# Three of every eight normalized tiles kept in SBUF between two graph convolutions

### Which function is being tuned?

```python
def gcn_conv(x, edge_index, W, b):          # with self-loops
    h = x @ W
    ...
    dis = jnp.where(deg > 0, jax.lax.rsqrt(deg), 0.0)
    norm = dis[src] * dis[dst]
    out = jax.ops.segment_sum(h[src] * norm[:, None], dst, num_segments=n)
    return out + b

h = jax.nn.relu(gcn_conv(x, edge_index, W1, b1))
out = gcn_conv(h, edge_index, W2, b2)
...
x = _layernorm(x + attention_layer(x, ...), axis=-1)   # these rows are x3
x = _layernorm(x + out, axis=-1)
```

### What was edited?

Tiles t with t mod 8 in (1, 4, 7), 29 of the 79, have their x3 written to one SBUF tensor of 29 x 512 numbers a partition that lives from the attention stage to the end. They are neither stored in `node_conv1` nor loaded in `node_conv2`. For them the second bias is added by VectorE in e4, one tile for each of the first 29 edge tiles; GpSimd adds it for the others as before. To make room, `node_conv1` applies its ReLU in place (z also serves as gz, so that z is overwritten only once its store is done), e4 writes the low parts over the gathered rows (so that the next gather into a buffer waits for the sums instead of the low parts), and the attention stage loads the weight that it splits into the kept tensor's space.

```diff
 SPLIT_AT = 14
-def edge_sums(nc, g, tag, rows, out, comp=None, by_degree=False, normed=True, in_order=False, then=()):
+def edge_sums(nc, g, tag, rows, out, comp=None, by_degree=False, normed=True, in_order=False, then=(), kept_bias=None):
...
             stats, mv = sb("stats", [P, S, 6]), sb("mv", [P, S, 2])
             std, rstd, shift, rdis = (sb(n, [P, S]) for n in ("std", "rstd", "shift", "rdis"))
         else:
-            x_hi, x_lo = ([sb(f"{n}{s}", [P, D], F32R) for s in range(S)] for n in ("x_hi", "x_lo"))
+            x_hi = [sb(f"x_hi{s}", [P, D], F32R) for s in range(S)]
+            x_lo = [part[:, :].bitcast(F32R) for part in x]
         got, stored = [sem(f"got{s}") for s in range(S)], [sem(f"stored{s}") for s in range(S)]
         measured, var_ready, std_ready = sem("measured"), sem("var_ready"), sem("std_ready")
         inverted, coef_ready, m_ready, masks_ready = sem("inverted"), sem("coef_ready"), sem("m_ready"), sem("masks_ready")
         half_summed, half_emptied = ([sem(f"{n}{c}") for c in range(2)] for n in ("summed", "emptied"))
         summed, emptied, scaled = half_summed[1], half_emptied[1], sem("scaled")
         high, low = sem("high"), sem("low")
+        if kept_bias is not None:
+            b_row, bias_in = sb("b_row", [P, D]), sem("bias_in")
         weights = Weights(nc, ctx, then) if then else None
         block = ctx.enter_context(nc.Block())
...
             def gather(i, s):
                 t = i * S + s
                 if i >= 1:
-                    pool.wait_ge(m_ready if normed else low, t - S + 1)
+                    pool.wait_ge(m_ready if normed else summed, t - S + 1)
                 nc.gpsimd.indirect_dma_start(x[s][:, :], None, rows, bass.IndirectOffsetOnAxis(g.src_row[:, 1, t:t + 1], 0),
                                              bounds_check=last_row, oob_is_err=False).then_inc(got[s], 16)
...
             def lows(i, s):
                 dve.wait_ge(high, i * S + s + 1)
-                nc.vector.tensor_tensor(x_lo[s][:, :], x[s][:, :], x_hi[s][:, :].bitcast(F32), ALU.subtract).then_inc(low, 1)
+                nc.vector.tensor_tensor(x_lo[s], x[s][:, :], x_hi[s][:, :].bitcast(F32), ALU.subtract).then_inc(low, 1)
             def masks(i, s):
                 t = i * S + s
...
                 nc.vector.tensor_scalar(shift[:, s:s + 1], mv[:, s, 0:1], r[:, s:s + 1], -1.0,
                                         ALU.mult, ALU.mult).then_inc(coef_ready, 1)
+            def add_bias(i, s):
+                t = i * S + s
+                if t == 0:
+                    dve.wait_ge(bias_in, 16)
+                if t < NKEPT:
+                    nc.vector.tensor_tensor(g.x3_kept[:, t, :], g.x3_kept[:, t, :], b_row[:, :], ALU.add)
+
             def split(i, s):
                 if weights and i * S + s == SPLIT_AT + 8:
                     weights.lows(dve)
             skewed(dve, ET, [(2, coefs), (0, measure), (0, aggregate), (-4, masks), (0, split)] if normed else
-                   [(0, lows), (-4, masks), (0, split)], S, ahead=4, peel=ET // S)
+                   [(0, lows), (-4, masks), (0, split)] + ([] if kept_bias is None else [(0, add_bias)]), S, ahead=4, peel=ET // S)
         @block.scalar
         def _(act):
...
             def load_weights(i, s):
                 if weights and i * S + s == 0:
                     sp.wait_ge(got[2], 16)
+                    if kept_bias is not None:
+                        sp.dma_start(b_row[:, :], bias_rows(kept_bias)).then_inc(bias_in, 16)
                     weights.load(sp)
             skewed(sp, ET, [(0, load_weights), (0, store)], S, peel=ET // S)
...
         ps = [ctx.enter_context(nc.psum_tensor(f"ea_ps{s}", [P, D], F32)) for s in range(K)]
         loaded, stored = [sem(f"loaded{s}") for s in range(K)], [sem(f"stored{s}") for s in range(K)]
         added, o_row, bias_in = [sem(f"added{s}") for s in range(K)], sb("o_row", [P, D]), sem("bias_in")
-        weights = Weights(nc, ctx, then)
+        weights = Weights(nc, ctx, then, full=[g.x3_kept[:, 0:KC, :]])
         weighed, masks_ready, y_done, high, low = sem("weighed"), sem("masks_ready"), sem("y_done"), sem("high"), sem("low")
         summed, emptied, s_high, s_low = sem("summed"), sem("emptied"), sem("s_high"), sem("s_low")
         block = ctx.enter_context(nc.Block())
...
 G4 = 4
 NG = -(-NT // G4)
 S8, B4 = 8, 4
+KEPT = (1, 4, 7)
+PASSED = (0, 2, 3, 5, 6)
+NKEPT = sum(len(range(s, NT, S8)) for s in KEPT)
+
+
+def kept_row(g, i, s):
+
+    return g.x3_kept[:, bass.ds(i * len(KEPT) + KEPT.index(s), 1), :].rearrange("p a n -> p (a n)")
 def bias_rows(src, n=D):
...
         sb = lambda n, s, d=F32: ctx.enter_context(nc.sbuf_tensor(f"n3_{n}", s, d))
         sem = lambda n: nc.alloc_semaphore(f"n3_{n}")
         _, _, w_hi, w_lo = split[0]
-        xb, x3, v, z, gz = ([sb(f"{n}{s}", [P, D]) for s in range(S)] for n in ("x", "x3", "v", "z", "gz"))
+        xb, v, z = ([sb(f"{n}{s}", [P, D]) for s in range(S)] for n in ("x", "v", "z"))
+        x3 = {s: sb(f"x3{s}", [P, D]) for s in PASSED}
+        x3_at = lambda i, s: kept_row(g, i, s) if s in KEPT else x3[s][:, :]
         vT_hi, vT_lo = ([sb(f"{n}{s}", [P, KC, P], F32R) for s in range(2)] for n in ("vT_hi", "vT_lo"))
         b_row, o_row = sb("b_row", [P, D]), sb("o_row", [P, D])
         idx, alone = sb("idx", [P, S], I32), sb("alone", [P, NT])
...
             def store_x3(i, s):
                 t = i * S + s
+                if s in KEPT:
+                    return
                 n = tile_rows(t)
                 sp.wait_ge(x3_ready, t + 1)
                 sp.dma_start(x3_out[bass.ds(t * P, n), :], x3[s][0:n, :]).then_inc(x3_stored[s], 16)
...
                 t = i * S + s
                 n = tile_rows(t)
                 sp.wait_ge(g_ready, t + 1)
-                sp.dma_start(g_out[bass.ds(t * P, n), :], gz[s][0:n, :]).then_inc(g_stored[s], 16)
+                sp.dma_start(g_out[bass.ds(t * P, n), :], z[s][0:n, :]).then_inc(g_stored[s], 16)
             skewed(sp, NT, [(-2, load), (5, store_x3), (11, store_g)], S, ahead=2, peel=3)
+            for s in PASSED:
+                sp.wait_ge(x3_stored[s], 16 * len(range(s, NT, S)))
             for s in range(S):
-                sp.wait_ge(x3_stored[s], 16 * len(range(s, NT, S)))
                 sp.wait_ge(g_stored[s], 16 * len(range(s, NT, S)))
         @block.gpsimd
...
             def apply(i, s):
                 t = i * S + s
                 act.wait_ge(coef_ready, t + 1)
-                if later(i):
+                if later(i) and s in PASSED:
                     act.wait_ge(x3_stored[s], i * 16)
                     act.wait_ge(v_ready, t - S + 1)
-                nc.scalar.activation(x3[s][:, :], xb[s][:, :], ACT.Identity, bias=shift[:, s:s + 1],
+                if s in KEPT:
+                    hold(act, coef_ready, t + 1, act_held)
+                nc.scalar.activation(x3_at(i, s), xb[s][:, :], ACT.Identity, bias=shift[:, s:s + 1],
                                      scale=rstd[:, s:s + 1]).then_inc(x3_ready, 1)
                 act.wait_ge(x3_ready, t + 1)
                 if later(i):
                     act.wait_ge(turned, t - S + 1)
-                nc.scalar.activation(v[s][:, :], x3[s][:, :], ACT.Copy, scale=g.dis[:, bass.ds(t, 1)]).then_inc(v_ready, 1)
+                if s in KEPT:
+                    hold(act, x3_ready, t + 1, act_held)
+                nc.scalar.activation(v[s][:, :], x3_at(i, s), ACT.Copy, scale=g.dis[:, bass.ds(t, 1)]).then_inc(v_ready, 1)
             def highs(i, s):
                 t = i * S + s
...
             def relu(i, s):
                 t = i * S + s
-                act.wait_ge(z_ready, t + 1)
-                if later(i):
-                    hold(act, g_stored[s], i * 16, act_held)
-
-                nc.scalar.activation(gz[s][:, :], z[s][:, :], ACT.Relu, scale=g.dis[:, bass.ds(t, 1)]).then_inc(g_ready, 1)
+                hold(act, z_ready, t + 1, act_held)
+                nc.scalar.activation(z[s][:, :], z[s][:, :], ACT.Relu, scale=g.dis[:, bass.ds(t, 1)]).then_inc(g_ready, 1)
             skewed(act, NT, [(7, highs), (10, relu), (4, apply), (2, root)], S, peel=3)
...
                 t = i * S + s
                 dve.wait_ge(z_done, t + 1)
                 if later(i):
-                    dve.wait_ge(g_ready, t - S + 1)
+                    dve.wait_ge(g_stored[s], i * 16)
                 nc.vector.scalar_tensor_tensor(z[s][:, :], ps[s % B][:, :], g.dis[:, bass.ds(t, 1)], b_row[:, :],
                                                ALU.mult, ALU.add).then_inc(z_ready, 1)
...
         sb = lambda n, s, d=F32: ctx.enter_context(nc.sbuf_tensor(f"n4_{n}", s, d))
         sem = lambda n: nc.alloc_semaphore(f"n4_{n}")
         _, _, w_hi, w_lo = split[0]
-        x3, v, pre, y = ([sb(f"{n}{s}", [P, D]) for s in range(S)] for n in ("x3", "v", "pre", "y"))
+        v, pre, y = ([sb(f"{n}{s}", [P, D]) for s in range(S)] for n in ("v", "pre", "y"))
```

(17 more changed lines are left out.)

### What did one profiled run look like?

The page is one execution under the profiler, slowest core; times in us unless marked ns, Lnnn a source line. Parts: engine busy times, 40 slices in busy tenths (PEclk is TensorE's granted clock), DMA queues, the critical chain, the costliest instruction groups (busy, mean ns, idle before and its releaser), DMA issues. The chain is left out here.

```text
span 2393.7 us, 38512 instructions
## 1 busy us (share of the span) xinstructions
PE 2072.8 (87%) x10309; PEld 1684.4 (70%) x10309; DVE 1657.8 (69%) x4601; ACT 1123.9 (47%) x2262; POOL 1217.3 (51%) x929
## 2 busy tenths in 40 slices
PE   5869996739999998959999996995779998869998
PEld 4747774627777777748888875885667776658876
DVE  5937775647888888646555556776788886647877
ACT  1546665725556565431111101234777776734444
POOL 1537536475667777322222202666344443658886
PEclk9979998968999999979999997998989999989999
DMA  1023327986888889453222214776799997989998
GB/s 36 10 89 113 104 83 188 230 176 149 196 199 210 212 204 221 101 208 110 87 87 88 83 49 111 180 170 177 257 257 295 294 293 213 312 229 322 322 319 242
DMA packets 235913, 432.44 MB, mean 181 GB/s; under 512 B 40601, under 2 KB 43018, under 8 KB 235554
## 3 DMA queue, kind: packets, MB, share of 16 engines
q0 software_dynamic: 80064, 165.05, 34.3%
q1 hardware_dynamic: 155746, 266.16, 31.6%
HBM read 266.33 MB, written 167.22 MB: 181 GB/s over the span
## 5 line engine op out<-in xcount | busy, mean ns | idle before, releaser
L1496 POOL DMA_INDIRECT n_v<-x_sums,n_idx x79 | 127.5, 1614 | 180.6 <-DVE n_idx L1575 173.0
L740 ACT ACTIVATE el_xT_hi<-el_psT 128x512 fp32r<-128x512 f32 x80 | 43.5, 596 | 306.6 <-PE el_psT L723 306.6
L686 POOL DMA_INDIRECT el_xs<-x,el_idx x40 | 40.8, 1020 | 286.9 <-DVE el_idx L752 283.8
L1241 POOL DMA_INDIRECT nm_u<-x_sums,nm_idx x79 | 123.7, 1566 | 116.8 <-issue 61.7
L1229 POOL DMA_INDIRECT nm_x<-messages,nm_idx x79 | 129.6, 1641 | 86.0 <-DMA nm_x<-in_x_dram 68.0
L1671 POOL DMA_INDIRECT n_v<-conv_sums,n_idx x79 | 123.5, 1563 | 55.9 <-DMA n_v<-conv_hidden 30.2
L1676 POOL TENSOR_TENSOR n_x<-n_x,n_b_row 128x512 f32<-128x512 f32 x79 | 138.7, 1770 | 0.0
L1283 PE MATMUL nm_ps<-w_hi,nm_hT_hi 128*128 128x512 f32 x316 | 130.4, 413 | 8.3 <-DVE nm_hT_lo L1389 8.2
L990 POOL DMA_INDIRECT ea_sums<-x,src_row x40 | 71.6, 1789 | 125.8 <-DVE ea_sums L1038 125.8
L1283 PE MATMUL nm_ps<-w_lo,nm_hT_hi 128*128 128x512 f32 x316 | 127.1, 402 | 0.0
L1283 PE MATMUL nm_ps<-w_hi,nm_hT_lo 128*128 128x512 f32 x316 | 126.8, 401 | 0.0
(11 more groups left out here) (361 smaller groups left out, 6738.6 us busy)
## 6 DMA issues: line engine op xcount, KB each, us to landing
x_sums<-e_sums SPq DMA_DIRECT2D x80, 256.0 KB, 4.5
nm_x<-in_x_dram SPq DMA_DIRECT2D x78, 256.0 KB, 3.5
x<-nm_y SPq DMA_DIRECT2D x78, 256.0 KB, 6.9
x_attended<-nm_y SPq DMA_DIRECT2D x78, 256.0 KB, 7.5
n_x<-x_attended SPq DMA_DIRECT2D x78, 256.0 KB, 4.7
x<-n_x SPq DMA_DIRECT2D x78, 256.0 KB, 4.3
conv_hidden<-n_gz SPq DMA_DIRECT2D x78, 256.0 KB, 4.5
n_v<-conv_hidden SPq DMA_DIRECT2D x78, 256.0 KB, 7.5
```

Of the source, the lines that this page charges most:

```text
L1241: nc.gpsimd.indirect_dma_start(u[r][:, :], None, comp_b, bass.IndirectOffsetOnAxis(idx[:, 1, h, r:r + 1], 0), bounds_check=last_sum, compu ...
L1496: nc.gpsimd.indirect_dma_start(v[s][:, :], None, comp_b, bass.IndirectOffsetOnAxis(idx[:, s:s + 1], 0), bounds_check=last_sum, compute_op= ...
```

### What were the times without the change?

| | |
|---|---|
| median of three runs | 2383.34 us |
| profiled execution: time, span | 2395.62 us, 2393.7 us |
| mean granted TensorE clock | 0.943 |
| busy: TensorE, VectorE, ScalarE, GpSimd | 2072.8, 1657.8, 1123.9, 1217.3 us |
| DMA | 432.44 MB, mean 181 GB/s |
| `node_conv1`, about | 1725 to 2020 us of the span |
| `edge_sums` e4, about | 2020 to 2110 us |
| `node_conv2`, about | 2110 to 2394 us |

### What was predicted before the run?

Transfers were taken to bound the first convolution, TensorE the second, and VectorE to nearly fill the edge sums. 2383 - 15 (first convolution) - 3 (second) + 6 (edge sums) = 2371 us, range 2357 to 2386.

### What happened to the run time?

The kernel now needs 0.8% more time.

The changed kernel took 2409.68 us (median of 20 runs, 2398.04 to 2423.67), the kernel before 2395.42 us in 20 runs of its own (2380.14 to 2429.78; its three first runs had given 2383.34). The ratio, taken over the runs in the chip's faster state alone, is 1.008, 95% interval 1.0059 to 1.01: some 14 to 24 us slower (the two medians lie 14.3 us apart), where 12 us faster was forecast. The profiled execution has a span of 2408.4 us (2393.7 before), 417.51 MB moved (432.44) and a granted clock of 0.939.

A forecast was written before the change was run, and what follows sets the result against it.

The forecast's parts named there:

- bytes pace the first convolution: First convolution's steady stretch: DMA engines look full (share 1.06, 299 GB/s), TensorE does not, so transfers set about 3.5 us a tile.
- 9% fewer bytes: First convolution: three eighths of one of four 256 KB transfers a tile go; by bytes alone the step falls to about 3.2 us.
- named the waits: First convolution: VectorE waits for ScalarE (21.1 us), that for transposes (50.4), those for gathered rows (35.8), read as transfers pacing it.
- The fraction of VectorE's waits that would go: First convolution: of VectorE's idle time only 21.1 us of waits can go; 15 us of them taken as gain.
- The floor that the prediction gave VectorE: First convolution: VectorE's 21.8 us busy in 25 are about 3.1 us a tile, stopping the step near 3.2 us.
- The edge sums: Stage between the convolutions: additions return on VectorE, a bias row loads late, gathers wait for the sums; 6 us lost.
- 29 additions that fill VectorE: Edge sums: 29 additions of about 692 ns, 20 us in all, make VectorE busy about 23 of 25 us.
- The prediction named the late row: Edge sums: the first addition on VectorE also waits for a bias row that is loaded late; no separate size given.
- The second convolution: 29 of 79 loads and 29 GpSimd additions of 1770 ns go, but TensorE bounds the stage: 3 us gained, mostly in its start.
- The strongest way to the slower side: VectorE paces the edge sums and late gathers add, 15 us lost; first convolution gains only 8 us: 2390 us.
- within 1%: Whole kernel: chance 0.81 of a time within 1%, against 0.16 faster and 0.03 slower by over 1%.

### Why was the prediction wrong?

**The main cause.** The first convolution got 11.1 us slower (304.7 to 315.8) because its pace is set by whether each gather lands in time, and leaving out three stores of eight changed the order in which transfers are issued around the gathers. The engine that issues direct transfers waits for a tile's x3 (its normalized rows) before it stores it. Where the store is left out, that wait goes too, and the store of the hidden rows and the next load leave sooner, in one step of the trace 0.85 and 1.57 us after a gather, where they had left 2.28 and 2.82 us after it. That gather landed after 7.08 us instead of 5.38, and VectorE waited 1.80 us. The gathers at this place of the ring of eight took 6.8 to 7.2 us every time, and 5.4 to 6.0 before. With one row of each kept tile stored, so that the wait and the order return while the bytes stay away, they took 5.3 to 5.6 us and the stage 299.5 us. That is 16.3 us of difference from the wait and a row of 2 KB behind it. So the loss of 11.1 us is 16.3 us from the lost wait, less 6.7 us that the missing bytes gave back (306.2 us with the kept tiles stored whole, 299.5 with one row of each), and 1.5 us between 304.7 and 306.2 that the other edits or the spread of single executions may be.

**The step that failed: bytes pace the first convolution.** The prediction took the DMA share of 1.06 at 299 GB/s, beside a TensorE that was not full, to mean that transfers set the step of 3.5 us, and so turned 9% fewer bytes into a shorter step. Three runs refute it. Without any x3 store the stage took 312.0 us at 214 GB/s, longer than with all of them. With the kept tiles' stores put back into the changed kernel it fell from 315.8 to 306.2. And with all stores but every gathered row used one step later, the stage of the kernel before took 286.1 us and the same engines moved 319 GB/s at a share of 1.08. So a share near 1 did not mean here that no more could be moved, and the rows read before the change had a sign of it: in the second convolution the share was 1.09 at 323 GB/s. Bytes had a part, 6.7 us of the 15 forecast, but only with the waits kept in place. The Trainium skill, "Perfetto Trace Analysis", section "Identifying the Most-Contended Engine", says that DMA should be judged by its HBM utilization instead of its occupancy, because 16 engines make occupancy misleading. On occupancy these runs agree, with shares of 1.04 at 296 GB/s and 1.08 at 319.

**What was read right and then not followed.** The prediction named the waits, VectorE for ScalarE, that for the transposes, those for the gathered rows, and called them a sign of full DMA engines. They were a sign of a deadline. VectorE writes a tile's gather index late in one step and needs the transposed rows early in the step three later, so a gather has about two steps, each 3.2 us when nothing is waited for. From the end of the index to the start of that read there are 7.4 us: two such steps, 0.23 us left of its own and 0.68 us of the third. A gather needs 8.1 us: 0.80 us until GpSimd issues it, a landing of 5.9 us (the median before), and 1.37 us for the transposes and ScalarE behind it. It just misses, by 0.7 us. An estimate from these: if each of the three steps that it spans waits a third of that, 0.23 us, the step is 3.46 us, and the steps before the change were 3.5 us, with 0.22 us of this wait a tile (11.7 us over 54 tiles). With a third step of time, in the kernel before, VectorE's waits went although the median landing was 7.8 us.

**The fraction of VectorE's waits that would go.** 15 of 21.1 us were taken as gain. Between 1770 and 1960 us of the span those waits grew from 11.7 us before to 20.2 us after. The floor that the prediction gave VectorE, 3.1 to 3.2 us a tile, was right: the steps without a wait take 3.23 us, and with the rows used a step later seven of eight are within 0.02 us of that. So the gain it spoke of was there, 18.6 us in the kernel before, but it was had by time for the gather and not by bytes.

**The edge sums: right in sign, another cause.** 6 us of loss were forecast and 9.0 us came (80.2 to 89.2). The forecast laid it mostly on 29 additions that fill VectorE. They took 685 ns each, where 692 had been forecast, and fit in; VectorE's wait of 6.91 us for the bias row is what costs. With that row loaded first the stage took 82.6 us. The row was asked for only once the third gather had landed, and it landed 5.6 us later. The prediction named the late row, but gave it no price.

**The second convolution: right in size, not in place.** 3 us were forecast, mostly in the stage's start, and 3.9 us came in the profiled pair. The stage took 277.3 to 279.1 us in the five kernels with kept tiles, and 280.9 to 282.6 us in the three without. But the start gave nothing: from its first load to the transposes of the 17th tile it took 65.0 us before and 65.3 after. The gain lies in the rest. TensorE, busy 25.00 of 25 us in the stretch that was read, waited for gathered rows in a few later steps before the change (it was busy 24.22 of the 25 us from 2260 us on, and single steps took up to 3.9 us in place of 3.2), and in none after it.

**The chances.** The strongest way to the slower side was given as 2390 us, with VectorE as the pace of the edge sums. The way that came true, a stage that gets slower with fewer transfers, was not among them. That the change stayed within 1%, which was given 0.81, is luck: it did so on the other side, by a loss that was not foreseen. Of the 38.7 us between 2371 and 2409.68, about 26 lie in the first convolution (15 of gain forecast, 11.1 of loss), and 12.1 in the base, whose three first runs gave 2383.34 and 20 runs 2395.42.

### What carries over to other kernels?

Before bytes are cut where DMA engines look full, look whether a wait repeats for one kind of transfer, and how much time the program gives that transfer between its issue and its use. If it is a deadline, one more step of lag is the test and, here, the cure: it was worth 18.6 us of 304.7 with every byte in place. A transfer that is taken out takes its wait with it, so what stood behind it on the same queue leaves earlier and can run into others; and a small row that a whole engine waits for belongs ahead of the loop, not behind its first loads.

### What did the runs show of the hardware that was not expected?

- 29 stores of 256 KB that nobody reads made a stage faster (306.2 us with them, 315.8 us without), by what their wait did to the order of issue.
- Gathers whose own issue was 1.6 us long landed later when a store and a load on the other queue followed them within 1.6 us: at one place of the ring of eight 6.8 to 7.2 us after their issue, against 5.4 to 6.0 us in the kernel before, where the store came 2.1 to 2.5 us after them and the load 2.7 to 3.1 us. Which of the two does it was not separated. The Trainium skill, "DMA: Bandwidth & Descriptors", section "Queues, rings and completion order", says that each DMA engine goes round between the queues that have work for it. The landings fit that, but no run here shows the engines' turns themselves.
- The DMA share went from 1.04 to 1.08, and the rate from 296 to 319 GB/s, with the same transfers a tile, once VectorE no longer waited for the gathered rows.
- In the edge sums GpSimd's issue of a gather took 1244 ns on average with the additions on VectorE, and 1036 ns in the kernel before, which has none, as these two groups show, of after and of before. Why was not tried, and the stage's time doesn't show it.

```profile
L503 POOL DMA_INDIRECT e_x<-conv_hidden,src_row x40 | 49.8, 1244 | 38.9 <-POOLq L2238 15.5 <-PE e_ps L621 15.5 <-issue 7.9
```

```profile
L500 POOL DMA_INDIRECT e_x<-conv_hidden,src_row x40 | 41.5, 1036 | 36.7 <-POOLq L2204 15.6 <-DVE e_x_lo L524 15.0 <-issue 6.1
```
